# A wait on TensorE's queries ahead of GpSimd's sum of the rotated keys, in a vision tower of one layer

## The diff under test

GpSimd's sum of the keys gets one more wait: it starts only when TensorE has finished both halves of the queries of the same block (`q_mm` counts two for each block). The sum itself, and what waits for it, stay as they were.

```diff
@@ -1207,6 +1207,7 @@
                     dst = q_sb[:, j, :, :]
                 else:
                     wait(pool, kt_mm, 2 * own(i, j, -1))
+                    pool.wait_ge(q_mm, 2 * own(i, j))
                     dst = k_sb[:, :, :]
                 pool.wait_ge(rope_mult, 2 * own(i, j, -1) + m + 1)
                 pool.tensor_tensor(dst[:, 0, :], by_cos[:, m, 0, :], by_sin[:, m, 1, :], ALU.subtract)
```

## What the kernel has to compute

```python
h = tokenizer(x, pos_emb, dense_w, dense_b)          # (16, 1024, 256)
h = concatenate([cls_tok, h], axis=1)                # (16, 1025, 256)

def attn(X):                                         # X = layernorm(h)
    Q, K, V = rope(X @ W_Q), rope(X @ W_K), X @ W_V
    ret = einsum('bqd,bkd->bqk', Q, K) * D           # D[n, m] = GAMMA**(n - m) for n >= m
    return ret @ V

def rope(x):                                         # x0, x1: even and odd columns
    return stack([x0 * cos - x1 * sin, x1 * cos + x0 * sin])

h = h + attn(layernorm(h))
h = h + moe(layernorm(h))                            # softmax router, top 2 of 8, GELU experts
```

## The kernel as it stood

| | |
|---|---|
| median of 3 runs | 1453.39 us (1453.31 to 1453.52) |
| time of the profiled execution | 1453.22 us, span 1451.4 us |
| mean granted TensorE clock | 0.969 of full speed |
| TensorE matmul, busy | 1291.3 us (89%) |
| VectorE, busy | 1051.9 us (72%) |
| GpSimd, busy | 974.9 us (67%) |
| ScalarE, busy | 729.4 us (50%) |

### Its profile

One profiled execution on the slowest core, in us unless ns is written; L12 is line 12 of the kernel. 1 busy time (PEld: TensorE's weight loads), 2 busy tenths in 40 slices (PEclk: granted clock), 3 DMA queues, 4 the chain that ended last, 5 costly groups with the idle time before them and its releaser, 6 DMA issues. The chain is left out here.

```text
span 1451.4 us, 28866 instructions
## 1 busy us (share of the span) xinstructions
PE 1291.3 (89%) x8082; PEld 1131.5 (78%) x8083; DVE 1051.9 (72%) x2964; ACT 729.4 (50%) x1400; POOL 974.9 (67%) x822
## 2 busy tenths in 40 slices
PE   5899999999999999999999933999999989998982
PEld 5688888888888888888888833888888878877871
DVE  3688989989898989899898974555555555555551
ACT  1224333242424233342424225888888888887871
POOL 1246666566665666566666663688888888888887
PEclk9899999999999999999999975999999999999996
DMA  4712323131222313131222245788888888888875
GB/s 167 272 44 76 105 68 112 60 114 65 93 86 71 108 67 112 60 119 60 98 81 79 72 159 192 132 148 150 146 147 148 149 147 148 147 146 143 146 111 64
DMA packets 99537, 167.34 MB, mean 115 GB/s; under 512 B 15488, under 2 KB 75696, under 8 KB 99120
## 3 DMA queue, kind: packets, MB, share of 16 engines
q0 software_dynamic: 53952, 73.47, 27.4%
q1 hardware_dynamic: 45552, 93.47, 21.9%
HBM read 67.13 MB, written 99.77 MB: 115 GB/s over the span
## 5 line engine op out<-in xcount | busy, mean ns | idle before, releaser
L1587 POOL DMA_INDIRECT out<-raw,row_of x288 | 443.9, 1541 | 110.2 <-issue 66.4
L1222 POOL DMA_INDIRECT records<-rec,place_of x256 | 269.5, 1053 | 114.6 <-issue 69.9
L1410 PE MATMUL pair<-every,g_hi 128*128 x1152 | 225.1, 287 | 41.8 <-DVE y_full L1538 41.2
L718 ACT ACTIVATE kt_sb<-pair,key_scale 128x256 f32<-128x256 f32 x128 | 50.1, 474 | 394.6 <-PE pair L498 394.6
L1410 PEld LDWEIGHTS pair<-every,g_hi 128*128 128x128 f32 x1152 | 182.9, 190 | 69.6 <-issue 69.5
L1391 PE MATMUL pair<-x_hi,w_sb 128*128 128x512 f32 x576 | 199.3, 407 | 0.0
L1529 DVE TENSOR_TENSOR g_lo<-pair,g_hi 128x512 fp32r<-128x512 f32 x144 | 92.7, 685 | 128.7 <-ACT g_hi L1462 128.7
L1410 PE MATMUL pair<-every,g_lo 128*128 x576 | 163.1, 283 | 0.0
L1471 ACT ACTIVATE raw<-y_full,share 128x256 f32<-128x256 f32 x288 | 123.0, 497 | 47.5 <-DVE y_full L1538 47.2
L531 PE MATMUL pair<-z_sb,q_sb 128*128 128x264 f32 x512 | 134.8, 386 | 0.0
L1538 DVE TENSOR_TENSOR y_full<-pair,b_sb 128x512 f32<-128x512 f32 x144 | 92.8, 686 | 57.9 <-issue 52.8
(11 more groups left out here) (196 smaller groups left out, 3150.3 us busy)
## 6 DMA issues: line engine op xcount, KB each, us to landing
x_in<-records SPq DMA_DIRECT2D x72, 544.0 KB, 4.6
x_sb<-x_fm SPq DMA_DIRECT2D x32, 512.0 KB, 3.9
out<-r_sb SPq DMA_DIRECT2D x32, 512.0 KB, 3.5
records<-pad SPq DMA_DIRECT2D x15, 544.0 KB, 4.7
out<-raw,row_of POOLq DMA_INDIRECT x288
records<-rec,place_of POOLq DMA_INDIRECT x258, 2.5
raw<-w SPq DMA_DIRECT2D x16, 256.0 KB, 5.1
rope_sb<-rope SPq DMA_DIRECT2D x1, 2048.0 KB, 8.3
```

What stands on the lines that cost most here:

```text
L1222: pool.indirect_dma_start(records, bass.IndirectOffsetOnAxis(ap=place_of[:, j, n, c:c + 1], axis=0), rec[:, j, c, :], None).then_inc(scatt ...
L1410: mm = pe.matmul(dst, x[:, o, k, c * P:(c + 1) * P], w, start=(n == 0), stop=(n == 3 * KC - 1))
L1587: pool.indirect_dma_start(out, bass.IndirectOffsetOnAxis(ap=row_of[:, j, c:c + 1], axis=0), y_sb[:, j, c, :], None, compute_op=ALU.add).th ...
```

## Forecast, written ahead of the run

The prediction took TensorE to be paced by VectorE's sine product of the queries; 0.12 us lost in each of 32 blocks, 3.8 us, gave 1457.2 us, with a range of 1450.5 to 1462.5 us.

## On the chip

Change in run time: +0.21%.

The median went from 1452.99 us to 1456.25 us (13 runs each); the ratio is 1.0021, with a 95% interval of 1.0013 to 1.0030, that is 3.1 us (1.9 to 4.4 us) of 1453 us. The profiled execution after has a span of 1454.5 us against 1451.4 us, at a mean granted clock of 0.970 against 0.969.

What follows compares the result with a forecast made beforehand.

Steps and rivals of the forecast that it cites:

- within: Forecast outcome for the whole kernel: a time within 0.2% of the kernel before, given a chance of 0.33.
- slower: Forecast outcome for the whole kernel: slower by over 0.2%, given a chance of 0.45.
- The change adds only a delay, which GpSimd can afford.: GpSimd's keys' sum: only a wait is added, at least 0.25 us; GpSimd idles 3.98 us before the queries' sum.
- VectorE is held out while GpSimd adds.: VectorE beside GpSimd's sums: index copy 1.14 us and first comparison 1.21 us were read as held, second comparison 0.18 us.
- VectorE's loss passes to TensorE nearly in full.: TensorE waits 0.91 us for VectorE's queries' sine product, so VectorE's loss passes on once for each of 32 blocks.
- 0.12 us lost in each of 32 turns, 3.8 us.: VectorE ahead of the queries' sine product: loss taken as 0.12 us a block, times 32 blocks, 3.8 us.
- both comparisons were held: VectorE's comparisons each held once: the second ends near 304.07 instead of 303.93 us, losing 0.14, some 0.2 if GpSimd wakes late.
- the first slipped through: VectorE's first comparison also gets through; the next small operation takes its place and the loss is about nothing.
- The way to the other side: GpSimd wakes after VectorE's copy and both comparisons: saves about 0.1 us a block, 1450.2 us; faster by over 0.2%: 0.22.
- the modelled end of the queries' last matmuls: TensorE's last two queries' matmuls were reckoned to run until 301.54 us (300.92 plus 0.62); the keys' sum began at 301.29.

## Looking back

### Why the prediction was right

The main cause of the 3.1 us (ratio 1.0021, 1.0013 to 1.0030) is that VectorE stands still at its copies, comparisons and the like, whose operands are in SBUF alone, while GpSimd sums the keys, and that the change moved the two sums, 2.5 us together, from a start beside VectorE's index search to a place wholly among such operations. In each steady turn this lengthened VectorE's path from the keys' sine product to the queries' from 7.61 to 7.75 us on average, and TensorE waits at the end of that path. The interval excludes no change, but it reaches to both sides of the 0.2% that the prediction drew between "within" and "slower".

- **The change adds only a delay, which GpSimd can afford.** Right. With a wait that is already met in its place the kernel took 1453.60 us, a ratio of 1.0002 (0.9992 to 1.0012). GpSimd's idle time ahead of the queries' sum fell from 3.98 to 3.65 us and did not run out. A later sum is no cost in itself: held back 1.4 us further than in the kernel before, it gave 1449.66 us (ratio 0.9983).
- **VectorE is held out while GpSimd adds.** Right, and shown by moving the sum: the two long operations followed it to wherever it was put, and with the sum beside VectorE's products from PSUM none of them was left on VectorE's path, which fell to 5.7 us, and the kernel took 1417.57 us (ratio 0.9757, 0.9741 to 0.9774). The Trainium skill, in "SBUF — State Buffer", section "Who interferes with whom", says that a VectorE instruction with two SBUF inputs contends with a GpSimd instruction that reads SBUF, and that copies, casts and tensor_scalar can do so as well, when their operands allow a mode that uses both ports. The trace agrees for the sums: the comparison (two SBUF inputs) takes 1.21 to 1.27 us beside a sum and 0.19 us without one, and the cast of the indices 1.06 to 1.14 us and 0.17 us. It does not show for GpSimd's power of 128x4 elements, beside which an operation of VectorE with two SBUF inputs kept its 0.19 us. The product with one input in PSUM and one in SBUF takes 1.21 to 1.22 us either way.
- **VectorE's loss passes to TensorE nearly in full.** Right for the size of this change: TensorE's wait grew from 0.91 to 1.00 us a turn, and the turns grew by 3.6 us in all, beside 3.7 us on VectorE's path. It holds only while that wait lasts: when VectorE's path became 1.9 us shorter, the turn gained 1.04 us, because TensorE was then busy without a gap (619.85 us of 620).
- **0.12 us lost in each of 32 turns, 3.8 us.** Near, in part by luck: 3.6 us over 31 turns of the profile, 0.14 us in the steady ones. But 0.12 us was a mean of two cases, and the reason given for it was wrong. The prediction let the loss be 0.14 to 0.2 us if both comparisons were held, and nothing if the first slipped through. The first one did slip through, in nearly every turn, and the loss was 0.10 us even in the turn followed here. The start of the sum was mis-sized: reckoned as at least 0.25 us later, it came 0.38 us later against the keys' sine product (2.87 us behind it, where it was 2.49 us). The second sum ended 5.40 us behind that product instead of 4.97 us, 0.43 us later. As two more small operations were done by then, VectorE reached the copy that follows them 0.08 us after the second sum instead of 0.42 us, which gave 0.34 us back; what is left is the 0.10 us, within rounding. In the steady turns on average the sum started 0.47 us later and the loss was 0.14 us.
- **The way to the other side**, a sum so late that the copy and both comparisons are through, did not occur: the sum started 0.16 us after the modelled end of the queries' last matmuls, and in nearly every steady turn the second comparison was held.

### What to carry to other kernels

Where GpSimd sums tiles in SBUF, look at what VectorE runs beside it: a row of 0.2 us operations of which one or two take as long as the sum is a sign that they are held. A delay moves that cost rather than removing it as long as the sum still falls among such operations, and it paid well here only when the sum landed beside work of VectorE that reads PSUM: one wait cost 0.2%, the same wait on a later semaphore gained 0.2% with the sum still among such operations, and 2.4% with the sum beside the products. Then follow the gain on: nearly half of what VectorE saved was not passed on, because TensorE no longer waited for VectorE.

### What the runs showed of the hardware that was not expected

GpSimd's span in the trace is not in every case the time for which it holds VectorE out. Timeline of the kernel after, in the turn shown above:

```profile
301.97 1.04 POOL L1200 TENSOR_TENSOR first_rstd<-var_eps,half 128x4 f32<-128x4 f32 x1
...
302.44 0.19 DVE L934 TENSOR_TENSOR below<-lg,top 128x32 f32<-128x32 f32 x1
```

GpSimd's power of 128x4 elements shows 1.04 us, and a VectorE operation with two SBUF inputs runs in the middle of it in its usual 0.19 us. The sums of 128x512 elements, 1.25 to 1.31 us, hold the same kind of operation to their end. VectorE also gets a turn between two sums that follow each other at once: in each of the turns shown one held operation came through about when the first sum ended, while the second sum began. And VectorE's reciprocal and index search kept their 0.18 and 0.16 us beside a sum.
